# A four-direction selective scan on eight cores: rows of B and C by transfer, and 21 of 96 products on GpSimd

### What does this kernel compute?

```python
x_dbl = jnp.einsum('bkdl,kcd->bkcl', xs, x_proj_weight)           # xs: 4 directions of the image
dts, Bs, Cs = jnp.split(x_dbl, [R_RANK, R_RANK + N_STATE], axis=2) # N_STATE = 16
dts = jax.nn.softplus(jnp.einsum('bkrl,kdr->bkdl', dts, dt_projs_weight) + dt_projs_bias[None, :, :, None])
A = -jnp.exp(A_logs).reshape(K_DIRS, d, N_STATE)

def step(h_prev, t):                                              # over the 1024 positions
    x_t, dt_t, B_t, C_t = t
    dA = jnp.exp(dt_t[..., None] * A)
    dBx = (dt_t * x_t)[..., None] * B_t[:, :, None, :]
    h = dA * h_prev + dBx
    y = jnp.einsum('bkdn,bkn->bkd', h, C_t)
    return (h, y)
```

### What does the change do?

All rows of B and C are also stored to DRAM in fp32 (`rows`, 4 directions x 32 rows x 1024). C comes back by DMA, one request per direction and state, each to 32 partitions; only the first two rows of C of the first image still go through TensorE and ScalarE. For 21 of the 96 tiles (t = 11, 15, ..., 91) the row of B comes by DMA into a ring of two SBUF buffers, GpSimd multiplies it by dx, and ScalarE writes the decay into the PSUM input that TensorE would have filled. `rows` in SBUF holds only B. Sums run four tiles behind instead of three, and the copy-out of a unit's sum comes one tile later.

```diff
+C_DIRECT = 2
+C_EARLY = 4
-C_AT = 36
-DRAIN_AT, RESUME_AT = 5, 4
+DRAIN_AT, RESUME_AT = 6, 5
+B_LEAD, PRODUCT_LEAD, LAG = 7, 3, 4
+B_RING = 2
+ROWS_AT, C_AT = NS + 4, PER_IMAGE - NS + 4
...
+def by_pool(t):
+    return t % 4 == 4 - 1 and DIRECT + 2 <= t < TILES96 - 1
...
-    held = range(NS * u, NS * u + RESUME_AT - 2)
+    held = range(NS * u, NS * u + RESUME_AT - LAG + 1)
...
-    return [t - 3] if t >= 3 else []
+    return [t - LAG] if t >= LAG else []
...
     def _(sp):
+        def store_rows(m):
+            if m:
+                sp.wait_ge(evacuated, use_number("split", m, 0, 1) + 1)
+            else:
+                sp.wait_ge(rest_ready, 2)
+            sp.dma_start(d["rows"][m].rearrange("o n l -> (o n) l"), rest[:, :]).then_inc(rest_stored, 16)
+            sp.wait_ge(rest_stored, 16 * (m + 1))
+        def load_c(m, n):
+            for o in range(DIRS):
+                sp.dma_start(c_rep[quadrant(o), n, :], d["rows"][m, o, NS + n].unsqueeze(0).broadcast_to([32, L])).then_inc(c_loaded[n], 16)
+        def load_b(t):
+            used = [s for s in range(t) if by_pool(s) and b_slot(s) == b_slot(t)]
+            if used:
+                sp.wait_ge(scanned, used[-1] + 1)
+            for o in range(DIRS):
+                row = d["rows"][t // PER_IMAGE, o, t % NS]
+                sp.dma_start(sc.b_rep[quadrant(o), b_slot(t), :], row.unsqueeze(0).broadcast_to([32, L])).then_inc(b_loaded[b_slot(t)], 16)
...
+        store_rows(0)
+        for n in range(C_DIRECT, C_EARLY):
+            load_c(0, n)
         regroup(0)
-        win.load_constants(sp, d)
-        regroup(1)
+        for n in range(C_EARLY, DIRECT):
+            load_c(0, n)
+        for t in range(TILES96):
+            if by_pool(t + B_LEAD):
+                load_b(t + B_LEAD)
+            if t + DIRECT < NS:
+                load_c(0, t + DIRECT)
+            if t == NS:
+                win.load_constants(sp, d)
+            if t == ROWS_AT:
+                store_rows(1)
+                regroup(1)
+            if 0 <= t - C_AT < NS:
+                sp.wait_ge(weighted, PER_IMAGE - NS + t - C_AT + 1)
+                load_c(1, t - C_AT)
...
     def _(pe):
-            if t + 1 < TILES96:
+            if t + 1 < TILES96 and not by_pool(t + 1):
                 fill(t + 1)
...
     def _(act):
-            wait_earlier(act, scanned, t - DECAYS + 1)
+            wait_earlier(act, scanned, t - 1 if by_pool(t) else t - DECAYS + 1)
-            out(dt[:, u % 2, :], decay[:, t % DECAYS, :], ACT.Exp, scale=a_neg[:, index:index + 1]).then_inc(exp_ready, 1)
+            out(dt[:, u % 2, :], inputs[t % 2][:, :] if by_pool(t) else decay[:, t % DECAYS, :], ACT.Exp, scale=a_neg[:, index:index + 1]).then_inc(exp_ready, 1)
...
     def _(dve):
         def scan(t):
+            if by_pool(t):
+                dve.wait_ge(pool_multiplied, of_pool(t))
+                factor, term = inputs[t % 2], sc.b_rep[:, b_slot(t)]
+            else:
+                dve.wait_ge(multiplied, t + 1 - of_pool(t))
+                factor, term = decay[:, t % DECAYS], inputs[t % 2]
...
         for t in range(TILES96):
-            times_b(t)
+            if not by_pool(t):
+                times_b(t)
             scan(t)
...
     def _(pool):
+        def times_b(t):
+            pool.wait_ge(b_loaded[b_slot(t)], 16 * DIRS * ((of_pool(t) - 1) // B_RING + 1))
+            if t % NS < PRODUCT_LEAD:
+                pool.wait_ge(dx_ready, t // NS + 1)
+            product = sc.b_rep[:, b_slot(t)]
+            nc.gpsimd.tensor_tensor(product, dx[:, t // NS % 2, :], product, ALU.mult).then_inc(pool_multiplied, 1)
         def step(t):
+            if by_pool(t + PRODUCT_LEAD):
+                times_b(t + PRODUCT_LEAD)
+            if t < C_DIRECT:
+                pool.wait_ge(evacuated, use_number("C", 0, n, 1) + 1)
+            elif u % DB == 0:
+                pool.wait_ge(c_loaded[n], 16 * DIRS * (1 if n < C_DIRECT else u // DB + 1))
             if t < TILES96 - 1:
                 pool.wait_ge(scanned, t + 1)
                 nc.gpsimd.tensor_tensor(state[:, t % RING, :], state[:, t % RING, :], c_rep[:, n, :], ALU.mult).then_inc(weighted, 1)
```

More of the change, by code:

```diff
@@ L817, in _ @@
                     sp.dma_start(dst[:, :], d[name]).then_inc(sc.loaded, 16)
-                sp.dma_start(sc.pick[:, 0:2 * DIRECT, :], d["pick"]).then_inc(sc.loaded, 16)
+                sp.dma_start(sc.pick[:, 0:DIRECT + C_DIRECT, :], d["pick"]).then_inc(sc.loaded, 16)
                 sp.dma_start(sc.sel_f32, d["sel"].rearrange("p n m -> p (n m)")).then_inc(sc.loaded, 16)
@@ L1035, in __init__, with of_pool @@
         self.loaded, self.low_rank_loaded = nc.alloc_semaphore("scan_loaded"), nc.alloc_semaphore("scan_low_rank_loaded")
+def by_pool(t):
+    return t % 4 == 4 - 1 and DIRECT + 2 <= t < TILES96 - 1
+def of_pool(t):
+    return sum(by_pool(s) for s in range(t + 1))
 def bounce_plan():
@@ L1044, in put @@
         plan.append((tile, tile + AHEAD if read is None else read, kind, m, n, h))
[L1046 to L1049, removed]
+    for n in range(C_DIRECT):
+        for h in range(2):
+            put(n - AHEAD, "C", 0, n, h)
     for v in range(1, UNITS):
@@ L1097, in summed_at @@
     u, n = t // NS, t % NS
-    held = range(NS * u, NS * u + RESUME_AT - 2)
+    held = range(NS * u, NS * u + RESUME_AT - LAG + 1)
     if u and n < RESUME_AT:
-        return [s for s in (t - 3,) if s < NS * u]
+        return [s for s in (t - LAG,) if s < NS * u]
     if u and n == RESUME_AT:
         return list(held)
-    return [t - 3] if t >= 3 else []
+    return [t - LAG] if t >= LAG else []
 class ScanEnd:
@@ L1117, in scan_tiles @@
     t.rest, t.left, t.part = sb("rest", [P, L]), sb("left", [P, L]), sb("part", [P, 3, L], BF16)
-    t.rows = sb("rows", [SROWS, B, 2 * NS // GROUP, L], BF16)
+    t.rows = sb("rows", [SROWS, B, NS // GROUP, L], BF16)
+    t.b_rep = sb("b_rep", [P, B_RING, L])
     t.c_rep = sb("c_rep", [P, NS, L])
@@ L1136, in selective_scan @@
     names = ("sel_ready", "a_exp", "a_ready", "filled", "full", "evacuated", "dt_ready", "xs_ready", "dx_ready", "high_ready", "left_ready",
-             "mid_ready", "parts_ready", "exp_ready", "b_full", "multiplied", "scanned", "weighted", "last_weighted", "skip_ready", "summed",
-             "y_ready", "y_last_ready", "ds_ready", "parts_stored", "split_done", "raw_done", "xs_done", "rest_ready")
+             "mid_ready", "parts_ready", "exp_ready", "b_full", "multiplied", "pool_multiplied", "scanned", "weighted", "last_weighted", "skip_ready", "summed",
+             "y_ready", "y_last_ready", "ds_ready", "parts_stored", "rest_stored", "split_done", "raw_done", "xs_done", "rest_ready")
     (sel_ready, a_exp, a_ready, filled, full, evacuated, dt_ready, xs_ready, dx_ready, high_ready, left_ready,
-     mid_ready, parts_ready, exp_ready, b_full, multiplied, scanned, weighted, last_weighted, skip_ready, summed,
-     y_ready, y_last_ready, ds_ready, parts_stored, split_done, raw_done, xs_done, rest_ready) = map(ph.sem, names)
-    rows_loaded = [[ph.sem(f"rows_loaded{m}{g}") for g in range(2 * NS // GROUP)] for m in range(B)]
+     mid_ready, parts_ready, exp_ready, b_full, multiplied, pool_multiplied, scanned, weighted, last_weighted, skip_ready, summed,
+     y_ready, y_last_ready, ds_ready, parts_stored, rest_stored, split_done, raw_done, xs_done, rest_ready) = map(ph.sem, names)
+    rows_loaded = [[ph.sem(f"rows_loaded{m}{g}") for g in range(NS // GROUP)] for m in range(B)]
+    c_loaded = [ph.sem(f"c_loaded{n}") for n in range(NS)]
+    b_loaded = [ph.sem(f"b_loaded{n}") for n in range(B_RING)]
+    b_slot = lambda t: (of_pool(t) - 1) % B_RING
     quadrant = lambda o: slice(32 * o, 32 * o + 32)
@@ L1157, in regroup @@
             sp.wait_ge(parts_stored, 16 * (m + 1))
-            for g in (0, 2, 1, 3):
+            for g in range(NS // GROUP):
                 sp.dma_start(rows[:, m, g, :], d["parts"][m].rearrange("a (o g i) l -> g (a o) i l", o=DIRS, i=GROUP)[g]).then_inc(rows_loaded[m][g], 16)
+        store_rows(0)
+        for n in range(C_DIRECT, C_EARLY):
+            load_c(0, n)
         regroup(0)
-        win.load_constants(sp, d)
-        regroup(1)
+        for n in range(C_EARLY, DIRECT):
[13 more added lines that the diff above has]
+                load_c(1, t - C_AT)
     @block.tensor
@@ L1170, in use, with pick, spread @@
             return bounce[n % BOUNCES]
[L1172 to L1175, removed]
+        def pick(out, slot, h):
+            return nc.tensor.matmul(out, sc.pick[:, slot, :], rest[:, half(h)], start=True, stop=True)
+        def spread(out, m, n, h):
+            g = n // GROUP
             if h == 0:
@@ L1226, in fill @@
             for h in range(2):
-                last = spread(inputs[t % 2][:, half(h)], u // DB, n, 0, h, t < DIRECT)
+                out = inputs[t % 2][:, half(h)]
+                last = pick(out, n, h) if t < DIRECT else spread(out, u // DB, n, h)
             last.then_inc(b_full, 1)
```

(34 more changed lines are left out.)

### Where does the old version spend its time?

One profiled execution on the slowest core, in us unless ns is written; L12 is line 12 of the kernel. 1 busy time (PEld: TensorE's weight loads), 2 busy tenths in 40 slices (PEclk: granted clock), 3 DMA queues, 4 the chain that ended last, 5 costly groups with the idle time before them and its releaser, 6 DMA issues.

```text
span 785.9 us, 10787 instructions; the slowest of 8 cores (776.6 to 785.9 us)
## 1 busy us (share of the span) xinstructions
PE 641.0 (82%) x4314; PEld 338.0 (43%) x4314; DVE 540.7 (69%) x786; ACT 321.9 (41%) x464; POOL 315.6 (40%) x172
## 2 busy tenths in 40 slices
PE   0956479998738899979859979999869989798885
PEld 0655356665528343323323323223223237556664
DVE  3549635421484188898998899989999872866532
ACT  1258013321380477645346664335333401444341
POOL 4024022210000075768865767756776542221001
PEclk9975569985967799998999999999998998959969
DMA  7720340000103030001100000000001000000000
GB/s 160 212 51 4 90 141 1 0 1 18 48 5 79 0 105 1 0 1 40 40 1 1 0 0 1 1 1 1 0 0 26 1 0 1 2 1 12 12 1 20
DMA packets 18915, 21.20 MB, mean 27 GB/s; under 512 B 14841, under 2 KB 16082, under 8 KB 17938
## 3 DMA queue, kind: packets, MB, share of 16 engines
q1 hardware_dynamic: 18866, 20.52, 10.0%
HBM read 16.55 MB, written 3.96 MB: 26 GB/s over the span
## 4 chain that ended last, share of the span: by engine, by line
PE 38%; DVE 15%; issue 10%; ACT 3%; POOL 1%; DVEq 0%; ACTq 0%
PE s_banks L1219 12%; DVE s_banks L1403 6%; PE s_banks L1183 6%; PE s_banks L1201 4%; PE s_banks L1178 3%; DVE s_state L1409 3%; PE s_banks L1174 2%; PE s_banks L1717 1%; PE s_banks L1690 1%; PE s_banks L197 1%; PE s_banks L1711 1%; DVE s_c_rep L153 1%; ACT s_c_rep L1309 1%; DVE w_peak L1850 1%; PE s_banks L1661 1%
## 5 line engine op out<-in xcount | busy, mean ns | idle before, releaser
L1463 POOL TENSOR_TENSOR s_state<-s_state,s_c_rep 128x1024 f32<-128x1024 f32 x95 | 226.0, 2381 | 113.4 <-DVE s_state L1409 112.1
L1409 DVE TENSOR_TENSOR_SCAN s_state<-s_decay,s_banks 128x1024 f32<-128x1024 f32 x96 | 219.5, 2287 | 3.6 <-ACT s_decay L1309 0.3
L1219 PE MATMUL s_banks<-s_state,ident 128*128 128x512 f32 x384 | 189.5, 621 | 0.0
L1309 ACT ACTIVATE s_decay<-s_dt,s_a_neg 128x1024 f32<-128x1024 f32 x96 | 109.4, 1146 | 100.2 <-DVE s_state L1409 100.0
L1403 DVE TENSOR_TENSOR s_banks<-s_dx,s_banks 128x1024 f32<-128x1024 f32 x96 | 116.5, 1213 | 27.8 <-PE s_banks L1178 21.0
L1219 PEld LDWEIGHTS s_banks<-s_state,ident 128*128 128x128 f32 x384 | 73.2, 197 | 111.3 <-issue 88.9
L1178 PE MATMUL s_banks<-s_rows,s_sel 96*128 96x512 bf16 x232 | 67.1, 389 | 36.8 <-DVE s_state L1409 36.8
L1178 PEld LDWEIGHTS s_banks<-s_rows,s_sel 96*128 96x128 bf16 x232 | 20.3, 99 | 101.1 <-DVE s_state L1409 63.5
L145 POOL TENSOR_TENSOR w_w_n_rstd<-w_w_n_var,minus_half 128x4 f32<-128x4 f32 x12 | 12.2, 1014 | 75.9 <-DVE w_w_n_var L140 75.9
L1309 ACT ACTIVATE s_c_rep<-s_banks 128x512 f32<-128x512 f32 x64 | 35.0, 591 | 16.3 <-PE s_banks L1178 11.5
L1447 POOL TENSOR_TENSOR s_left<-s_rest,s_part 128x1024 f32<-128x1024 f32 x2 | 4.3, 2130 | 81.1 <-ACT s_part L1309 81.1
(11 more groups left out here) (221 smaller groups left out, 917.9 us busy)
## 6 DMA issues: line engine op xcount, KB each, us to landing
tw_chunk<-in_tw SPq DMA_DIRECT2D x5, 1152.0 KB, 16.1
tw_chunk<-in_tw SPq DMA_DIRECT2D x2, 1536.0 KB, 26.1
scratch_parts<-s_part SPq DMA_DIRECT2D x2, 768.0 KB, 3.5
s_rows<-scratch_parts SPq DMA_DIRECT2D x8, 192.0 KB
x<-in_x SPq DMA_DIRECT2D x2, 384.0 KB, 3.9
scratch_mix<-b_acc SPq DMA_DIRECT2D x3, 256.0 KB, 3.0
mix_sum<-scratch_mix SPq DMA_DIRECT2D x3, 256.0 KB, 3.9
scan_y<-in_pick SPq DMA_DIRECT2D x1, 768.0 KB, 5.2
```

Source lines behind the costliest of these rows:

```text
L1219: last = nc.tensor.matmul(ysum[:, half(h)], k.ident[:, :], state[:, t % RING, half(h)], start=(n == 0), stop=(n == NS - 1))
L1309: return nc.scalar.activation(dst, src, *a, **kw)
L1409: nc.vector.tensor_tensor_scan(state[:, t % RING, :], decay[:, t % DECAYS, :], inputs[t % 2][:, :], 0.0, ALU.mult, ALU.add).then_inc(scann ...
L1463: nc.gpsimd.tensor_tensor(state[:, t % RING, :], state[:, t % RING, :], c_rep[:, n, :], ALU.mult).then_inc(weighted, 1)
```

### How fast was the old version?

| | us |
|---|---|
| median of 3 runs | 794.03 (791.45 to 794.41) |
| profiled execution, its own time | 787.67 |
| span of the slowest core (core 7) in it | 785.9 |
| spans of the eight cores | 776.6 to 785.9 |

### What was predicted before the run?

VectorE was taken to pace the scan, with TensorE and GpSimd close behind. 25 us off, 5 to 8 us back from waits, about 10 us lost again: 22 us net, 794 to 772 us; 8 in 10 between 762 and 785 us.

### Did it help?

The kernel now needs 2.6% less time.

The changed kernel takes 773.0 us (median of 4 runs, 772.76 to 773.27) where the kernel before takes 792.93 us; the ratio is 0.9742, 95% interval 0.9716 to 0.9767. In the profiled execution, cores 0 to 3 ran at a lower granted clock than the others (medians 0.867 and 0.878), so rows after the change are those of core 7, as before, though core 0 was the slowest here (770.8 us).

The account below looks back on a forecast made before the run.

Parts of the forecast that it names:

- VectorE sets the pace and 25.5 us leave it: Scan stage: VectorE is busy 336 of 361 us; removing 21 products of 1.21 us takes off 25.5 us.
- Some 5 to 8 us come back from waits on TensorE: Scan stage: TensorE loses some 40 us of fills and C matmuls, returning 5 to 8 us of VectorE's 27 us waiting.
- About 10 us are lost again: Scan stage: TensorE, full at the first image's merging (480 to 531 us), and GpSimd take back about 10 us.
- GpSimd near VectorE's pace: Scan stage, per 16 tiles: GpSimd needs 50 us against VectorE's 51 us, so the close engines limit the gain.
- The way to slower: Scan stage: GpSimd's product stretches from 2.36 to 2.8 us, some 12 us over 84 tiles, 806 us; chance of slower 0.06.
- 56.5 us for 16 tiles: Scan stage: time of 16 tiles before the change, set against 59 us for 21 stretched GpSimd products.

### Why was the prediction right, and which of its steps was not?

The main cause of the measured gain is the 21 products taken off VectorE. With all products back on VectorE and the rest of the change kept, the kernel took 789.87 us, ratio 1.0024 to the kernel before: no gain. The scan stage, first to last scan, was then 355.4 us, and 334.8 with the products on GpSimd, 20.6 less.

The parts of the change can be added up in the stage. With C by transfer alone, the products on VectorE and the sums as in the kernel before, it went from 357.8 to 345.7 us, 12.1 less. The products made it 20.4 us shorter, 325.3 us, and the later copy-out and resumption of the sums, with a lag of four instead of three, 9.5 us longer, 334.8 us. So the products are the largest part, and C by transfer looked worthless without them only because the later resumption took its gain back.

- VectorE sets the pace and 25.5 us leave it. Right. Its products fell from 116.5 to 90.8 us busy, and the stage from 357.8 to 334.8 us.
- Some 5 to 8 us come back from waits on TensorE. Right in kind, and too small: C by transfer alone was worth 12.1 us of the stage. The 6.1 us at tiles 5 to 11 vanished. Putting the rows of C back on TensorE and ScalarE in the changed kernel made the stage 8.8 us longer and the kernel 780.85 us, ratio 0.9896.
- About 10 us are lost again because TensorE has no room while the first image is merged and GpSimd comes close to VectorE. This is the step that failed: the place was wrong, and the size too small. At the merging (tiles 60 to 72) waits grew by 1.9 us, 6.4 to 8.3. The largest loss was in the two constants that make the sum's copy-out and the resumption of the sums one tile later, which the prediction did not price. With those two put back alone and the sums still four behind, the kernel took 760.08 us, ratio 0.9628, and the stage 325.2 us: 9.6 us less. As changed, TensorE stands nearly idle while the sums are held (0.42 of 4.40 us busy), starts them late and at a granted clock of 0.60, so partly at 1.2 GHz, and a fill that VectorE waits for comes after them; the eight matmuls of two sums took 5.93 us, against 1.98 + 1.88 us. Besides these 9.6 us, VectorE's waits, counted as the time between scans above the bare 3.45 or 2.24 us, grew by about 5 us where the products went to GpSimd (17.9 us with C by transfer alone, 22.9 with the products too and the sums resumed as in the kernel before), most of it at the adds below.
- GpSimd near VectorE's pace was no cost by itself. In the kernel that resumes earlier it was busy 23.00 of 23.00 us in one stretch while VectorE was busy 22.48. Giving two of the 21 products back to VectorE, where GpSimd was fullest, left the stage at 335.2 us.
- A second loss was not foreseen: four adds of VectorE with both inputs in SBUF, in the middle of the scan, took 5.9 us instead of 1.95 because GpSimd, now without pauses, held them up (last section).
- The way to slower, products of 2.8 us on GpSimd, did not come: 2.35 us, 2.44 at most. The Trainium skill, "GPSIMD Engine Reference", section "Engine selection", has GpSimd about twice as slow as VectorE on elementwise work with two inputs; the trace agrees, 2.35 against 1.21 us, though VectorE's product has one input in PSUM. The prediction also set its price against 56.5 us for 16 tiles; with its waits the kernel before took 60.3 us for 16 (357.8 / 95 x 16), so 59 us on GpSimd would not by itself have been slower. Nor did a transferred row come late: GpSimd shows no wait on a transfer on core 7.

So 773.0 us lay at the predicted 772, and in part by luck: in the stage more came back than was counted (12.1 us against 5 to 8) and more was lost (9.6 and some 5 us against 10). Without the later resumption the stage would have lost 32.6 us (357.8 to 325.2). The rest of the kernel, taken as constant, took 149.3 us instead of 145.4 (147.1 on cores 4 to 7). In four other executions of the changed kernel the median core spans 763 to 767 us, 779.6 in the profile before: 13 to 16 us less, so by this estimate 7 to 10 of the 23.0 us came back outside the stage there.

### What carries over to other kernels?

Moving work from the engine that sets the pace to one that is half idle paid most of its length here (25.4 us of products, 20.4 to 20.6 us of stage), even with the helper then busy without pause for long stretches. GpSimd makes its products three tiles ahead; whether that slack is the reason was not tried. Look next at the small constants that come with such a move: shifting one wait by a tile left the engine that feeds the pacing one idle, brought it back at a lower clock with the pacing engine's next input behind the late work, and cost 9.6 us. Price each constant of a change as a move in the program order of the engine that feeds the pacing one. Take parts back in pairs as well as one by one, since a loss can hide a gain, and measure a stage by itself when the rest of the kernel varies by as much as the gain.

### What did the runs show of the hardware?

At four instructions of VectorE with both inputs in SBUF, VectorE and GpSimd held each other up. They are bias adds in the scan (128 x 384, fp32, SBUF to SBUF); core 7, the kernel before and then after, with the shortest, median and longest in ns:

```profile
L1543 DVE TENSOR_TENSOR w_bias<-w_bias,w_mask x4: 546/549/550, 474.7 to 476.1; 128x384 f32<-128x384 f32 x4
```

```profile
L1614 DVE TENSOR_TENSOR w_bias<-w_bias,w_mask x4: 555/556/4481, 456.7 to 462.0; 128x384 f32<-128x384 f32 x4
```

After, GpSimd's timeline at these adds, with the start and the length of each instruction:

```profile
456.08 2.35 POOL L1522 TENSOR_TENSOR s_b_rep<-s_dx,s_b_rep 128x1024 f32<-128x1024 f32 x1
458.38 2.35 POOL L1534 TENSOR_TENSOR s_state<-s_state,s_c_rep 128x1024 f32<-128x1024 f32 x1
466.17 2.36 POOL L1534 TENSOR_TENSOR s_state<-s_state,s_c_rep 128x1024 f32<-128x1024 f32 x1 [5.44 <-DVE s_state L1469]
```

One add took 4.48 us, about as long as what was left of two GpSimd instructions in a row, which end at 460.73 us; the other three took 0.56 us each. On five of the eight cores it was one add of about 4.5 us, on three cores one of 2.2 us and one of 2.7 us. Before, VectorE came first and GpSimd gave way: its multiplication that began during the adds took 4.04 us instead of 2.36:

```profile
474.79 4.04 POOL L1463 TENSOR_TENSOR s_state<-s_state,s_c_rep 128x1024 f32<-128x1024 f32 x1 [1.09 <-DVE s_state L1409]
```

With the products back on VectorE and the rest of the change kept, the adds again took 0.55 us each on every core, and GpSimd's multiplication beside them 4.03 us: the products on GpSimd, which leave it busy when the adds begin, are what turned the order round.

Scans and products with one input in PSUM showed nothing of it: 2.287 us for the scan with its term in PSUM before and after, however busy GpSimd was. The Trainium skill, "SBUF — State Buffer", section "Who interferes with whom", says that a VectorE instruction with two SBUF inputs contends with a GpSimd instruction that reads SBUF, and that the order of issue decides which one blocks; these rows agree in both orders.
